# Four-layer graph network, pipelined by groups of four graphs: three transposes moved from TensorE to block swaps by DMA and VectorE, two additions to GpSimd, one relu to ScalarE

**Profiler page.** The page is one execution under the profiler, slowest core; times in us unless marked ns, Lnnn a source line. Parts: engine busy times, 40 slices in busy tenths (PEclk is TensorE's granted clock), DMA queues, the critical chain, the costliest instruction groups (busy, mean ns, idle before and its releaser), DMA issues.

```text
span 939.8 us, 19550 instructions
## 1 busy us (share of the span) xinstructions
PE 880.6 (94%) x6368; PEld 825.1 (88%) x6368; DVE 848.5 (90%) x3282; ACT 801.4 (85%) x1794; POOL 351.3 (37%) x302
## 2 busy tenths in 40 slices
PE   2349999999999999999999999999999999999995
PEld 1348999999999999999999999999999999999984
DVE  4588999999999999999999999999999999999754
ACT  3547999999999999999998999999999999998863
POOL 3233443443434334334443444434434334342210
PEclk9959999999999999999999999999999999999997
DMA  6111111011112110211111011111110111200000
GB/s 168 34 34 35 35 47 46 16 43 45 36 46 47 46 42 17 46 35 46 46 46 46 30 29 46 35 46 46 46 47 14 44 44 37 47 12 13 12 12 23
DMA packets 120966, 37.19 MB, mean 40 GB/s; under 512 B 70048, under 2 KB 120608, under 8 KB 120736
## 3 DMA queue, kind: packets, MB, share of 16 engines
q1 hardware_dynamic: 120864, 35.94, 16.2%
HBM read 27.54 MB, written 8.39 MB: 38 GB/s over the span
## 4 chain that ended last, share of the span: by engine, by line
PE 90%; DVE 4%; ACT 3%; SPq 1%; issue 1%; DMA 1%; POOL 0%; DVEq 0%; ACTq 0%
PE bank_conv L862 12%; PE bank_conv L863 11%; PE bank_conv L864 11%; PE bank_c L855 9%; PE bank_a L855 6%; PE bank_a L849 5%; PE bank_hn L855 3%; PE bank_rb L964 3%; PE bank_in L855 3%; PE bank_rb L855 3%; PE bank_z L862 2%; PE bank_rb L863 2%; PE bank_z L864 2%; PE bank_rb L864 2%; PE bank_rb L862 2%; PE bank_z L863 2%
## 5 line engine op out<-in xcount | busy, mean ns | idle before, releaser
L862 PE MATMUL bank_conv<-c_hi,w_hi 128*128 128x264 f32 (+1 forms) x544 | 161.1, 296 | 1.2 <-DVE c_lo L661 1.2
L863 PE MATMUL bank_conv<-c_lo,w_hi 128*128 128x264 f32 (+1 forms) x544 | 156.1, 287 | 0.0
L864 PE MATMUL bank_conv<-c_hi,w_lo 128*128 128x264 f32 (+1 forms) x544 | 155.8, 286 | 0.0
L862 PEld LDWEIGHTS bank_conv<-c_hi,w_hi 128*128 128x128 f32 x544 | 102.6, 189 | 4.3 <-DVE c_lo L661 1.6
L863 PEld LDWEIGHTS bank_conv<-c_lo,w_hi 128*128 128x128 f32 x544 | 102.4, 188 | 4.2
L385 POOL TENSOR_TENSOR rsd<-pind,neg_half 128x8 f32<-128x8 f32 x32 | 52.4, 1636 | 140.1 <-DVE pind L834 140.1
L864 PEld LDWEIGHTS bank_conv<-c_hi,w_lo 128*128 128x128 f32 x544 | 102.6, 189 | 0.0
L862 PE MATMUL bank_conv<-cs_hi,w_hi 128*128 128x256 f32 x288 | 84.8, 295 | 0.0
L602 DVE BATCH_NORM_STATS2 st<-x 128x6 f32<-128x128 f32 x384 | 83.5, 281 | 1.2
L863 PE MATMUL bank_conv<-cs_lo,w_hi 128*128 128x256 f32 x288 | 82.4, 286 | 0.0
L864 PE MATMUL bank_conv<-cs_hi,w_lo 128*128 128x256 f32 x288 | 82.3, 286 | 0.0
(11 more groups left out here) (209 smaller groups left out, 3078.7 us busy)
## 6 DMA issues: line engine op xcount, KB each, us to landing
x_in<-in_x SPq DMA_DIRECT2D x32, 256.0 KB, 2.9
adj_in<-in_adj SPq DMA_DIRECT2D x32, 256.0 KB, 3.5
adj_b<-in_adj SPq DMA_DIRECT2D x128, 64.0 KB, 3.3
out<-x SPq DMA_DIRECT2D x32, 256.0 KB, 2.3
w_raw<-in_conv_t SPq DMA_DIRECT2D x1, 1088.0 KB, 5.5
w_raw<-in_ih_t SPq DMA_DIRECT2D x1, 384.0 KB, 5.2
w_raw<-in_hh_t SPq DMA_DIRECT2D x1, 192.0 KB, 4.9
b_bc<-in_rows SPq DMA_DIRECT2D x2, 64.0 KB, 3.4
```

Of the source, the lines that this page charges most:

```text
L862: nc.tensor.matmul(dst, w_hi[:, w], hi, start=start, stop=False)
L863: nc.tensor.matmul(dst, w_hi[:, w], lo, start=False, stop=False)
L864: return nc.tensor.matmul(dst, w_lo[:, w], hi, start=False, stop=stop)
```

**Starting point.**

| | before |
|---|---|
| time, median of 3 | 941.41 us |
| profiled execution: time / span | 943.33 us / 939.8 us |
| busy over the span | PE 880.6 (94%), DVE 848.5 (90%), ACT 801.4 (85%), POOL 351.3 (37%) |
| chain that ended last | PE 90%, DVE 4%, ACT 3% |
| DMA packets / bytes | 120966 / 37.19 MB |
| VectorE, x1 = x_in + u0, 128x512 | 692 ns |
| VectorE, x4 = bank_rb + x3, 128x512 | 681 ns |
| ScalarE, h0t and ht out of PSUM with relu | 598 and 597 ns |
| ScalarE, 128x128 with scale and bias / with scale alone | 486 / 390 ns |
| GpSimd, x2b = x2 + row, 128x512 | 1294 ns |

**Computes.**

```python
h = max(layernorm(x), 0); x = x + L0(h, adj, nodemask, W, b)      # relu(D^-1/2 (A+I) D^-1/2 (h W^T + b))
h = max(layernorm(x), 0); x = x + L1(h, adj, ...)                 # layernorm, x W_self + (I - S A S) x W_neigh, softplus
h = max(layernorm(x), 0); x = x + L2(h, adj, weight, bias)        # d A d (h W) + bias
h = max(layernorm(x), 0); x = x + L3(h, ones, ...)                # L3, for h of one graph [128 nodes, 128 features]:
    xc = h.T
    c  = relu(bn1(conv1d(xc, conv1_w, width 1)))
    x_conv = relu(bn2(conv1d(c, conv2_w, width 17, pad 8)) + xc).T
    s  = h @ w_se.T + b_se;  A = exp(-|s_i - s_j|^2);  x_nmp = (A * adj) @ relu(h @ w_msg.T + b_msg)
    gi = concat(x_conv, x_nmp) @ w_ih.T + b_ih;  gh = h @ w_hh.T + b_hh
    r, z = sigmoid(gi_r + gh_r), sigmoid(gi_z + gh_z);  n = tanh(gi_n + r * gh_n)
    return (1 - z) * n + z * h
```

**Change tried.** The three TensorE transposes go. Instead ScalarE applies relu as it makes `xh0` and `xh3` (now two buffers each); SyncE moves the 32x32 blocks of each tile from SBUF to SBUF, 16 transfers a tile, and VectorE transposes within the blocks. The result is transposed within blocks by VectorE (`xt`), GpSimd adds it to `x3b`, a block-swapped copy of `x3`, and four transfers store it with blocks swapped. GpSimd also adds `x1`. The relu of x1 less its mean (`cc`) goes to ScalarE. Factors of the last gate are regrouped (a bias of ln 2), `w_raw` shares memory with later tiles, some semaphores are merged, and the order of operations in all five engine programs is new: `steps` runs k from -4 to NG+8, the result is stored in step k for group k-6. Cut to its core:

```diff
+            def swap_blocks(dst, src, sem):
                 for b in range(BLOCKS):
+                    for c in range(BLOCKS):
+                        sp.dma_start(dst[c * BLOCK:(c + 1) * BLOCK, :, b * BLOCK:(b + 1) * BLOCK],
+                                     src[b * BLOCK:(b + 1) * BLOCK, :, c * BLOCK:(c + 1) * BLOCK]).then_inc(sem, 16)
...
# SyncE, one step
+                if on[2]:
+                    sp.wait_ge(S["xh0_done"], k + 2)
+                    wait(sp, S["h0t_done"], k)
+                    swap_blocks(h0b[:, q], xh0[:, q], h0b_loaded[q])
+                if on[-5]:
+                    sp.wait_ge(S["x4_done"], k - 5)
+                    for c in range(BLOCKS):
+                        sp.dma_start(out_s[k - 6][c], x4[c * BLOCK:(c + 1) * BLOCK, p].rearrange("p g (b i) -> p (g b) i", i=BLOCK)).then_inc(x_stored[p], 16)
+                if on[-1]:
+                    sp.wait_ge(S["x3_done"], k - 1)
+                    wait(sp, S["x4_done"], k - 5)
+                    swap_blocks(x3b[:, (s + 2) % 4], x3[:, (s + 2) % 4], x3b_loaded[(s + 2) % 4])
...
+                if on[0]:
+                    sp.wait_ge(S["xh3_done"], k)
+                    wait(sp, S["ht_done"], k - 2)
+                    swap_blocks(h3b[:, q], xh3[:, q], h3b_loaded[q])
-                    sp.dma_start(out_g[k - 1], x4[:, (s + 1) % 2]).then_inc(x_stored[(s + 1) % 2], 16)
...
# GpSimd
+                if on[-3]:
+                    pool.wait_ge(x3b_loaded[s], ((k - 4) // 4 + 1) * 16 * BLOCKS * BLOCKS)
+                    pool.wait_ge(S["xt_done"], k - 3)
+                    nc.gpsimd.tensor_tensor(x4[:, p], xt[:], x3b[:, s], ALU.add).then_inc(S["x4_done"], 1)
...
+                    nc.gpsimd.tensor_tensor(x1[:], x_in[:, p], u0[:], ALU.add).then_inc(S["x1_done"], 1)
...
# ScalarE
+                    for g in range(G):
+                        last = nc.scalar.activation(cc[:, g], x1[:, g], ACT.Relu, bias=nm1[:, g:g + 1])
-                    nc.scalar.activation(ht[:, p], XA[:], ACT.Relu).then_inc(S["ht_done"], 1)
-                    nc.scalar.activation(ht_hi[:, p], XA[:], ACT.Relu).then_inc(S["ht_hi_done"], 1)
+                    nc.scalar.activation(ht_hi[:, p], ht[:, p], ACT.Copy).then_inc(S["ht_hi_done"], 1)
-                    nc.scalar.activation(h0t[:], XA[:], ACT.Relu).then_inc(S["h0t_done"], 1)
...
# VectorE
+                    dve.wait_ge(h0b_loaded[p], (u + 1) * 16 * BLOCKS * BLOCKS)
+                    nc.vector.transpose(h0t[:], h0b[:, p]).then_inc(S["h0t_done"], 1)
+                    nc.vector.transpose(ht[:, p], h3b[:, p]).then_inc(S["ht_done"], 1)
+                    nc.vector.transpose(xt[:], ot[:]).then_inc(S["xt_done"], 1)
+                    nc.vector.tensor_scalar(nm1[:], mv1[:, :, 0], -1.0, None, ALU.mult).then_inc(S["nm1_done"], 1)
-                    nc.vector.tensor_tensor(x1[:], x_in[:, q], u0[:], ALU.add).then_inc(S["x1_done"], 1)
-                        last = nc.vector.tensor_scalar(cc[:, g], x1[:, g], mv1[:, g, 0:1], mv1[:, g, 0:1], ALU.max, ALU.subtract)
-                    nc.vector.scalar_tensor_tensor(x4[:, q], XB, -1.0, x3[:, (s + 1) % 4], ALU.add, ALU.add).then_inc(S["x4_done"], 1)
...
# TensorE
-                    transposes(XA, xh3).then_inc(S["ht_psum"], 1)
-                    transposes(XB, ot).then_inc(S["ot_psum"], 1)
-                    transposes(XA, xh0).then_inc(S["h0t_psum"], 1)
```

More of the change, by code:

```diff
@@ L2 @@
 from concourse import mybir
+import math
 from contextlib import ExitStack
@@ L76, in graph_net @@
     adj_s = adj.rearrange("(s g) (c j) (b i) -> s b j (g c) i", g=G, j=BLOCK, i=BLOCK)
-    out_g = out.rearrange("(s g) n f -> s n g f", g=G)
+    out_s = out.rearrange("(s g) (b j) (c i) -> s c j (g b) i", g=G, j=BLOCK, i=BLOCK)
     with ExitStack() as ctx:
@@ L168, in graph_net @@
         nm3 = sb("nm3", [P, G])
-        xh3 = sb("xh3", [P, G, P])
+        x3b = sb("x3b", [P, 4, G, P])
+        xh3 = sb("xh3", [P, 2, G, P])
+        h3b = sb("h3b", [P, 2, G, P])
         ht = sb("ht", [P, 2, G, P])
@@ L198, in graph_net @@
         xc_lo = sb("xc_lo", [P, G, P], f32r)
+        with nc.sbuf_tensor("w_raw", [P, N_SPLIT, P], f32) as w_raw:
+            pass
         ge = sb("ge", [P, 2, GP])
@@ L280, in graph_net, with wait @@
         x_stored = (S["x_stored_0"], S["x_stored_1"])
-        def wait(eng, sem, n):
+        h3b_loaded = S["h3b_loaded_0"], S["h3b_loaded_1"]
+        h0b_loaded = S["h0b_loaded_0"], S["h0b_loaded_1"]
+        x3b_loaded = [S[f"x3b_loaded_{i}"] for i in range(4)]
+        def wait(eng, sem, n, each=1):
             if n > 0:
-                eng.wait_ge(sem, min(n, NG))
+                eng.wait_ge(sem, each * min(n, NG))
         def steps(eng, body):
             def peeled(k):
-                body(k, k // 2, k % 4, {ahead: 1 <= k + ahead <= NG for ahead in range(-3, 6)})
-            for k in range(-4, NG + 4):
+                body(k, k // 2, k % 4, {ahead: 1 <= k + ahead <= NG for ahead in range(-8, 6)})
+            for k in range(-4, NG + 9):
                 peeled(k)
@@ L349, in body @@
-                if k == -3:
+                if k == 0:
                     load_weights()
+                if on[3]:
+                    wait(sp, S["x1_done"], k + 1)
+                    wait(sp, S["x1_done"], k + 1)
+                    sp.sem_inc(S["tick"], 1)
+                    sp.dma_start(x_in[:, p], x_g[k + 2]).then_inc(x_loaded[p], 16)
+                if on[4]:
+                    wait(sp, S["deg_done"], k + 2)
+                    sp.sem_inc(S["tick"], 1)
+                    sp.dma_start(adj_in[:, q], adj_g[k + 3]).then_inc(adj_loaded[q], 16)
@@ new lines, in body @@
+                if on[-1]:
+                    sp.wait_ge(S["x3_done"], k - 1)
+                    wait(sp, S["x4_done"], k - 5)
+                    sp.sem_inc(S["tick"], 1)
+                    swap_blocks(x3b[:, (s + 2) % 4], x3[:, (s + 2) % 4], x3b_loaded[(s + 2) % 4])
+                if on[3]:
+                    wait(sp, S["adj_t_done"], k + 1)
+                    sp.sem_inc(S["tick"], 1)
+                    for b in range(BLOCKS):
+                        sp.dma_start(adj_b[b * BLOCK:(b + 1) * BLOCK, p].rearrange("p g (c i) -> p (g c) i", i=BLOCK),
+                                     adj_s[k + 2][b]).then_inc(adj_b_loaded[p], 16)
@@ L430, in body @@
                 p, q = s % 2, (s + 1) % 2
+                if on[-1]:
+                    act.wait_ge(S["gez_done"], k - 1)
+                    nc.scalar.activation(ge[:], ge[:], ACT.Ln, bias=1.0).then_inc(S["gl_done"], 1)
+                if on[2]:
+                    act.wait_ge(S["nm1_done"], k + 2)
+                    for g in range(G):
+                        last = nc.scalar.activation(cc[:, g], x1[:, g], ACT.Relu, bias=nm1[:, g:g + 1])
+                    last.then_inc(S["c_done"], 1)
+                if on[0]:
+                    act.wait_ge(S["sq_done"], k)
+                    nc.scalar.activation(pair(dr, 0, 2), both(S_ONE), ACT.Copy).then_inc(S["r_hi_done"], 1)
+                    if k < 2:
+                        act.wait_ge(S["pads_set"], 6)
+                    act.wait_ge(S["sq_done"], k)
+                    nc.scalar.activation(pair(dl, 0, 1), both(P), ACT.Copy).then_inc(S["l_hi_done"], 1)
+                if on[1]:
+                    act.wait_ge(S["nm2_done"], k + 1)
+                    scaled(h2, x2, r2d, nm2, S["h2_done"], ACT.Relu)
+                if on[0]:
+                    act.wait_ge(S["l_psum"], k)
+                    nc.scalar.activation(dlt[:], DLT, ACT.Copy).then_inc(S["dlt_done"], 1)
+                if on[-1]:
+                    act.wait_ge(S["gl_done"], k - 1)
+                    wait(act, S["zd_done"], k - 2)
+                    nc.scalar.activation(rz[:], ge[:], ACT.Exp, scale=-1.0).then_inc(S["rz_done"], 1)
+                if on[0]:
+                    act.wait_ge(S["convp_done"], k)
+                    nc.scalar.activation(pe_sb[:, 0], CP[:, :, 0:HALF], ACT.Identity, bias=bnb[:, 1:2],
+                                         scale=bns[:, 1:2]).then_inc(S["pea_done"], 1)
+                    act.wait_ge(S["convp_done"], k)
+                    nc.scalar.activation(pe_sb[:, 1], CP[:, :, 1:HALF + 1], ACT.Identity, bias=bnb[:, 1:2],
+                                         scale=bns_n[:]).then_inc(S["peb_done"], 1)
+                if on[1]:
+                    act.wait_ge(S["a2_done"], k + 1)
+                    nc.scalar.activation(z2t[:], GR, ACT.Copy).then_inc(S["z2t_done"], 1)
                 if on[2]:
@@ L446, in body @@
                     nc.scalar.activation(z1t[:], XA[:], ACT.Identity, bias=vec[:, 1:2], scale=vec[:, 0:1]).then_inc(S["z1t_done"], 1)
+                if on[0]:
+                    act.wait_ge(S["r_psum"], k)
+                    for g in range(G):
+                        last = nc.scalar.activation(drt[KROWS * g:KROWS * (g + 1), g], DRT[KROWS * g:KROWS * (g + 1)], ACT.Copy)
+                    last.then_inc(S["drt_done"], 1)
```

(240 more changed lines are left out.)

536 lines of the change are left out of this document (193 added, 343 removed).

**After the run.** The kernel now needs 54.3% more time.

The changed kernel takes 1454.79 us (median of 4 runs), the kernel before 941.88 us beside it: a ratio of 1.543, 95% interval 1.541 to 1.546. It is 513 us slower, far outside the range of 922 to 988 us.

What follows compares the result with a forecast made beforehand. SyncE's issuing was taken as the bound: 32 steps of 27.8 us make 890 us, plus some 20 us before the first swap and 40 us after the last, 950 us; range 922 to 988 us.

Steps and rivals of the forecast that it cites:

- SyncE's queue: SyncE issues every transfer; 58 issues a step where there were 7 make its queue the bound, 27.8 us a step.
- The price of an issue: On SyncE, two equal small loads back to back start 0.47 us apart; each of 48 swap transfers was priced so.
- The sum: SyncE's issues in one step: 48 x 0.47 + 8 x 0.53 + 2 x 0.49 = 27.8 us.
- Without a wait: SyncE's 27.8 us a step counted its issues alone, with no time in which SyncE waits for other engines.
- Fill and drain: Outside the 32 steps: some 20 us before the first swap and 40 us after the last.
- The engines' side: Compute engines alone: 26.2 us a step, VectorE setting the pace; about 930 us if swaps issue in 0.42 us or less.
- The transposes on TensorE: Taking 12 transposes of 273 ns out of a TensorE step saves 3.3 us, so TensorE would need 23.7 us.

**Why the prediction was wrong.**

The direction and the bound were right, the size was not: 950 us forecast, 1454.79 us measured.

- **The main cause: SyncE's queue.** The forecast said that 58 issues a step in place of 7 make SyncE the bound. They do. With the same bytes and 95% of the packets moved by 4 transfers a tile and not 16, so with 22 issues a step, the kernel took 930.01 us in place of 1454.79: 525 us, more than the whole loss of 513. The chain that ended last is 69% SyncE after the change, and the DMA engines are 24% busy from 400 to 654 us.
- **The price of an issue was mis-sized.** The sum took 0.47 us for each swap transfer, from loads of DRAM into SBUF. A swap transfer goes from SBUF to SBUF, and one starts every 0.64 us (16 in 10.26 us). With the same 16 transfers read from DRAM the issue fell from 0.60 to 0.43 us and the kernel to 1218.56 us; with a quarter of the packets it stayed at 0.59 us and 1428.26 us (single runs). The term is 48 x 0.17 = 8.2 us a step too small, 261 us over 32 steps. That is about half of the 505 us missed.
- **"Without a wait" was wrong.** The sum added up issues and nothing else. SyncE waits 6 us in every step: the step's last swap transfer lands (1.83 us from the start of its issue, 1.2 from its end), then the transpose of `ht` (0.72), `ht_hi` (0.63), `xc_hi` (0.52), `u0` (1.18) and x1 on GpSimd (1.48) follow, and SyncE's next step begins with a load that needs x1. Moving that load behind the first swap of the step took the kernel to 1317.16 us, 138 us less, and SyncE's waits from 53.0 to 3.8 us in 400. The diff shows the ring: x1's wait is first in the step and the swap of xh3 last. And with the swaps read from DRAM besides, 1129.38 us, a second ring, through TensorE and ScalarE to xh3, holds SyncE for 3 us a step; there the ring sets the step and not the queue, whose lines are 22% of the chain. A sum of issues is a lower bound of a step, no more.
- **How the 505 us divide.** Fill and drain is here what is left of the span when 32 steps are taken off, so the sums close by themselves; what they show is the size of each part. From 950 us: 261 us for the price of an issue; 67 us (32 x 2.1) for the other 2.1 us by which the step with x_in loaded later, 38.1 us, exceeds 27.8 + 8.2; 36 us more fill and drain (1315.4 - 32 x 38.11 = 96 us in place of 60; the kernel before, counted so, has 75): 1314, where that kernel took 1317. The ring brings the step to 43.70 us, 179 us more, and fill and drain to 56 us, 40 less: 1453.
- **The engines' side came out in number.** The forecast gave 26.2 us a step for the rest of the change, VectorE 25.5 and ScalarE 25.4 us busy, and 930 us if the queue were fast enough. With 22 issues a step the kernel showed 26.35, 25.7, 25.4 and 930.01 us. But it had VectorE set the pace alone, with TensorE at 23.7 us; TensorE was busy 26.2 us a step and has 36% of the chain that ended last, VectorE 27% and ScalarE 25%. That the number held is in part luck.
- **The transposes on TensorE were priced too high,** though it decided nothing. The 273 ns of one is its own duration, and matmuls overlap: in the chain of waits of the kernel before, four of them take 0.45 us. By that, as an estimate, twelve are 1.3 us, not 3.3, and TensorE would need 25.7 us, not 23.7. With all of them gone and 22 issues a step, TensorE's busy time in the whole run fell from 880.6 to 848.9 us, 1.0 us a step. The row:

```profile
38.94 0.45 PE bank_a L849 x4
```

- **The range was too narrow.** It allowed 0.42 to about 0.5 us an issue and never asked what a transfer between two places in SBUF costs, of which the kernel before has none, nor what each of SyncE's waits needs from the swap before it.

**What to carry to other kernels.**

Count the issues of one queue in a step and multiply by the time between two issues back to back; here bytes and packets said nearly nothing of it. Take that time from a transfer with the same two ends: here it was 0.47 us from DRAM and 0.64 us within SBUF, with little difference by the pieces, so 48 small transfers took 31 us where the whole step before took 27. Then follow the queue's first wait in a step back through the engines: if it leads to the queue's own last transfer, landing and all operations between are added to the step, as the 6 us were here, and moving one load within the list took 138 us off.

**What the runs showed of the hardware.**

- The time for which an issue holds SyncE depends on where both ends lie and hardly on the pieces: within SBUF 0.59 us with 32 pieces, 0.60 with 128 and 0.63 with 512; from DRAM to SBUF 0.43 with 128. Among the other transfers of these kernels between DRAM and SBUF the medians lie between 0.38 us (load of x_in) and 0.51 us (the stores by four), in either direction; the store of a whole tile in the kernel before takes 0.40. The Trainium skill, "Perfetto Trace Analysis", "DMA Instruction — HWDGE (DVE, Sync)", says that such a span ends when the sequencer is free again and does not show the data's movement; the trace agrees, as a swap's data landed 1.83 us after the start of its issue, 1.2 us after the end. Why a transfer with both ends in SBUF is dearer, no run here shows.
- Some issues take 0.9 to 2.0 us between neighbours of 0.60, with nothing that the trace shows as a wait (the longest of h0b from 500 to 900 us is 1977 ns). What causes them stays open.
- Three times as many packets did not slow the landing of the large loads: with 22 issues a step, 374408 packets in 930 us, x_in lands in 2.9 us and adj_in in 3.4; before, with 120966 packets in 942 us, in 2.9 and 3.6.
- TensorE waits in every step after the change, and the granted clock from 400 to 654 us is 0.81 where it was 1.00. With 22 issues a step it is 1.00 again. It can have little part in the loss, since TensorE's lines are 4% of the chain that ended last.
